# Transposed 16-bit operand of a gate-up-down layer: split row-wise and turned by DMA, where TensorE turned it and the split followed; with five smaller changes of order

### What is the reference?

```python
# layer 1 (x: 2048 x 512)
x_hat = fft(x) + cumsum(conj(fft(x @ Wq)) * fft(x @ Wk) * fft(x @ Wv), axis=-2)
t_args = conj(fft(x @ Ws)) * x_hat
h = relu(concat(t_args.real, t_args.imag) @ W1 + b1) @ W2 + b2
x_hat = x_hat + fft(x @ Wt) * complex(h) - fft(x @ Ws) * t_args
x = layernorm(x + real(ifft(x_hat)))
# layer 2 (I = 1408; weights: 4-bit values times a scale per group of 128 inputs)
gate_up = x @ w_gu.T
h = silu(gate_up[:, :1408]) * gate_up[:, 1408:]
y = h @ w_down.T
x = layernorm(x + y / sqrt(mean(y * y) + 1e-6))
```

### Which lines change?

For the second to fourth tile of phase C the rows are loaded early into a free buffer as they lie. While the tile before is worked, ScalarE and VectorE split them, row-wise, to a high and a low 16-bit part, one row block after each of blocks 2 and 3 and two after block 4. Eight DMA transposes per tile, issued by SyncE, write these parts turned into an operand buffer, of which there are now two, used in turn. TensorE waits for them before the tile's first product and no longer transposes between tiles. The accumulators of gate and up alternate across tiles too, and the loops over the tiles of phase C are written out.

The five changes of order: the first weight chunk is loaded ahead of the transform matrix, which comes in two halves, and ScalarE and VectorE split that matrix after the chunk's first high part and the first low part; VectorE makes the low part of phase B's second hidden block in the middle of its last work of phase A; the silu of block 0 goes ahead of the first parts of block 1; the high part of the last block goes behind the next tile's first parts; GpSimd's last spectral step goes from beside block 6 to beside block 7. After the tile of phase C that closes layer 2 the residual is read from the rows' buffer.

```diff
-POOL_C = {1: Z_SHARED[1:2], 2: Z_SHARED[2:5], 3: Z_SHARED[5:6], 5: Z_SHARED[6:9], 6: Z_SHARED[9:]}
-BETWEEN = (2, 5, 6)
+POOL_C = {1: Z_SHARED[1:2], 2: Z_SHARED[2:5], 3: Z_SHARED[5:6], 5: Z_SHARED[6:9], 6: Z_SHARED[9:11], 7: Z_SHARED[11:]}
+BETWEEN = (2, 5, 6, 7)
...
 DVE_C_END = ["stat3", "aggr3"]
+SPLIT_AT = {2: (0,), 3: (1,), 4: (2, 3)}
...
-        def acc(j, i):
-            return praw[:, i, j % 2]
+        def acc(t, j, i):
+            return praw[:, i, (j + t) % 2]
+
+        free_slot = b_slot(2 * NI + 3)
+        rows = raw_of_slots[free_slot // EARLY][:, free_slot % EARLY:free_slot % EARLY + 2].rearrange(
+            "q s h n -> q (s h) n")
+        split_rows = gu16[:, free_slot + 2:free_slot + 4]
+        x16_odd = gu16[:, free_slot + 4:free_slot + 6]
+
+        def operand_c(t):
+            return x16_odd if t % 2 else x16
 
         def hid_c(j):
...
-            sp.dma_start(dft_raw, dft).then_inc(ld_dft, 16)
-            for k in range(KT):
+            sp.dma_start(raw(0)[:, 0], wT[0, :, 0]).then_inc(ld_chunk[0], 16)
+            for k in range(KH):
+                sp.dma_start(dft_raw[:, k], dft[:, k]).then_inc(ld_dft[k], 16)
+            for k in range(1, KT):
                 sp.dma_start(raw(0)[:, k], wT[0, :, k]).then_inc(ld_chunk[k], 16)
             for w in (1, 2):
...
             sp.wait_ge(pe_b, PB.at(NT - 1, "tr3"))
             load_ug(NT - 1, 0)
+
+            def load_rows(t):
+                sp.dma_start(rows, x1_d[bass.ds(t, 1)].rearrange("a s q n -> (a q) s n")).then_inc(ld_rows, 16)
+
+            def turn_rows(t):
+                for s in range(KT):
+                    sp.wait_ge(dve_c, VC.at(t - 1, f"xl{s}"))
+                    for l in range(2):
+                        sp.dma_start_transpose(operand_c(t)[:, l, :, s * P:(s + 1) * P], split_rows[:, l, s]
+                                               ).then_inc(ld_turned, 16)
+
+            sp.wait_ge(pe_b, PB.at(NT - 1, f"w2_{NH - 1}"))
+            load_rows(1)
             sp.wait_ge(dve_b, VB.at(NT, Z_MADE[0]))
             load_ug(NT - 1, 1)
-            sp.wait_ge(pool_b, GB.at(NT, "zu_i1"))
-            sp.wait_ge(dve_b, VB.at(NT, Z_MADE[1]))
-            load_x1(1)
+            turn_rows(1)
+            load_rows(2)
 
...
-            with sp.Fori(1, NT - 1) as t:
-                sp.wait_ge(pe_c, PC.at(t - 1, "tr3"))
-                load_x1(t + 1)
+            for t in range(1, NT - 1):
+                sp.wait_ge(pe_c, PC.at(t - 1, f"up{NI - 1}_{KT - 1}"))
+                turn_rows(t + 1)
+                if t + 2 < NT:
+                    load_rows(t + 2)
                 c_tile(t)
...
-                pool.wait_ge(act_c, AC.at(t, f"hi{j}"))
+                pool.wait_ge(act_c, AC.at(t + j // (NI - 1), f"hi{j}"))
...
+                        if i == 0:
+                            transform_hi(p)
 
...
+                if j == 1:
+                    silu(t, 0, first)
                 if j < NI:
                     first_part(t, j, first)
                 if not first and j == 2:
                     y_out(t, 3)
 
             def after_gate(t, j, first):
-                if 1 <= j < NI:
+                if 2 <= j < NI:
                     silu(t, j - 1, first)
...
 
+            def row_hi(t, rs):
+                act.wait_ge(ld_rows, 16 * (t + 1))
+                if t:
+                    act.wait_ge(ld_turned, 32 * KT * t)
+                for s in rs:
+                    nc.scalar.activation(split_rows[:, 0, s], rows[:, s], ACT.Copy, scale=X_SCALE
+                                         ).then_inc(act_c, AC.step(f"xh{s}"))
+
             def ffn(t, first, start):
 
                 for j in range(start, NI + 1):
-                    if j > start:
-                        before_gate(t, j, first)
+                    before_gate(t, j, first)
                     after_gate(t, j, first)
...
+                    if t < NT - 1 and j in SPLIT_AT:
+                        row_hi(t, SPLIT_AT[j])
+
+            def last_block_and_next(t):
+                silu(t, NI - 1, t == 0)
+                before_gate(t + 1, 0, False)
+                hidden_hi(t, NI - 1, t == 0)
 
             act.wait_ge(gu_scaled, 1)
...
-            before_gate(0, 0, True)
             ffn(0, True, 0)
-            next_from_ring(0, True)
-            before_gate(1, 0, False)
+            last_block_and_next(0)
             row_deviations((KT - 1,))
             back_to_silu(2)
             act.wait_ge(warmed, 3)
-            ffn_head(1, TURN, 1)
-            with act.Fori(1, NT - 1) as t:
-                ffn(t, False, TURN)
-                next_from_ring(t, False)
-                ffn_head(t + 1, TURN)
-            ffn(NT - 1, False, TURN)
...
 
-            for k in range(KH):
+            def transform_lo(k):
                 dve.wait_ge(f_hi, k + 1)
                 tt(w_out(X_, 1, k), quad(dft_raw[:, k]), w_out(X_, 0, k).bitcast(F32), ALU.subtract).then_inc(f_lo, 1)
+
             weight_sum(0, 0)
             weight_dif(0, 0)
             for i in range(KT):
-                if i + 1 < KT:
-                    weight_sum(0, i + 1)
-                weight_lo(0, 0, i)
-                weight_lo(0, 1, i)
+                if i:
+                    if i + 1 < KT:
+                        weight_sum(0, i + 1)
+                    weight_lo(0, 0, i)
+                    weight_lo(0, 1, i)
+                else:
+                    weight_lo(0, 0, 0)
+                    transform_lo(0)
+                    transform_lo(1)
+                    weight_sum(0, 1)
+                    weight_lo(0, 1, 0)
                 if i + 1 < KT:
...
                 tt(W[2], W[5], W[2], ALU.mult).then_inc(dve_a, did("u_r"))
+                if (t, p) == (NT - 1, 1):
+                    hidden_lo(0, 1)
...
+                    if t < NT - 1:
+                        row_lo(t, SPLIT_AT.get(j, ()))
...
-            def next_from_ring(t):
-                transposed_lo(lambda k: NBANK // 2 + k, act_c, lambda n: AC.at(t, n), VC, dve_c)
+            def row_lo(t, rs):
+                for s in rs:
+                    dve.wait_ge(act_c, AC.at(t, f"xh{s}"))
+                    stt(split_rows[:, 1, s], rows[:, s], X_SCALE, split_rows[:, 0, s], ALU.mult, ALU.subtract
+                        ).then_inc(dve_c, VC.step(f"xl{s}"))
 
             dve.wait_ge(gu_scaled, 1)
             ffn(0, True)
-            next_from_ring(0)
             extra(NT, DVE_C_END, True)
-            for t in range(1, NT - 1):
+            for t in range(1, NT):
                 ffn(t, False)
-                next_from_ring(t)
-            ffn(NT - 1, False)
             half, h = halves[0], hid_c(NI - 1)
             dve.wait_ge(end_silu, 1)
             dve.wait_ge(dve_c, VC.at(NT - 1, f"up{NI - 1}_3"))
...
+                    if (w, k, p) == (0, 0, 0):
+                        pe.wait_ge(f_lo, h + 1)
                     x = [wbuf(w)[:, l, 2 * p + h, k * P:(k + 1) * P] for l in range(2)]
                     f0 = a_slot(X_, p, 0)
                     f = [arena[:, f0:f0 + 2, l, h * P:(h + 1) * P] for l in range(2)]
                     mm = product(ps[:, n % NBANK, p * HALF:(p + 1) * HALF], x, f, h == 0, h == 1)
                 return mm
 
-            pe.wait_ge(f_lo, KH)
             for k in range(KT):
...
                     bank_free(t, (name, j, g), first)
-                    if j == 0 and i == 0:
-                        pe.wait_ge(*((dve_b, VB.at(NT - 1, f"rlo{g}")) if first else (dve_c, VC.at(t - 1, f"rlo{g}"))))
+                    if first and j == 0 and i == 0:
+                        pe.wait_ge(dve_b, VB.at(NT - 1, f"rlo{g}"))
+                    elif (j, g, i) == (0, 0, 0):
+                        pe.wait_ge(ld_turned, 32 * KT * t)
                     w = gu16[:, gu_slot(j), i, g * P:(g + 1) * P]
                     o = ps[:, bank[first][name, j, g]]
-                    x_h, x_l = x16[:, 0, g], x16[:, 1, g]
+                    x_h, x_l = operand_c(t)[:, 0, g], operand_c(t)[:, 1, g]
                     nc.tensor.matmul(o, w, x_h, start=True, stop=False)
                     nc.tensor.matmul(o, w, x_l, start=False, stop=True).then_inc(pe_c, PC.step(f"{name}{j}_{g}"))
...
-                for k in () if last else range(KT):
-                    if k == 0:
-                        pe.wait_ge(ld_stage, t * 16 + 16 * (2 * NT + 2))
-                    pe.wait_ge(*left(t, ring[first][k - 4]))
-                    transpose(k, NBANK // 2 + k, pe_c, PC)
...
-            with pe.Fori(1, NT - 1) as t:
+            for t in range(1, NT - 1):
```

More of the change, by code:

```diff
@@ L49 @@
 FP8_BITS = -0x71717172
-TURN = 2
 WARM_UP = 14
@@ L205, in c_names @@
             pe += [f"prev{j}_{g}"] if j < 2 else []
+            act += ["silu0"] if (j, g) == (1, 0) else []
             to = act if g == 0 else dve
             to += [f"gate{j}_{g}", f"up{j}_{g}"]
+            act += [f"hi{NI - 1}"] if (j, g) == (0, 0) else []
             dve += ["rstd", "norm0", "norm1"] if (j, g) == (NI - 2, 3) else []
```

(68 more changed lines are left out.)

### Where does the old version spend its time?

How to read it: one execution, slowest core, us unless ns; L and a number is a source line. 1 busy time by engine, 2 the same in 40 slices (tenths; PEclk the granted TensorE clock), 3 DMA queues, 4 the chain that set the end, 5 groups by cost and what they waited for, 6 DMA issues and landing times. The chain is left out here.

```text
span 950.7 us, 12895 instructions
## 1 busy us (share of the span) xinstructions
PE 933.6 (98%) x4334; PEld 702.2 (74%) x4334; DVE 647.0 (68%) x1119; ACT 417.2 (44%) x710; POOL 216.2 (23%) x183
## 2 busy tenths in 40 slices
PE   8999999999999999999999999999999999999996
PEld 6988888888887888888888888885566555555553
DVE  7978888988977566122321256668878698698697
ACT  5623233232244444322622254545437546546546
POOL 1400000001210001700270000003856343343343
PEclk9999999999999999999999999999999999999998
DMA  7122121025875001110211021112111201201102
GB/s 292 71 107 111 67 95 44 38 111 168 273 265 195 17 1 45 45 45 1 88 44 44 0 89 61 51 53 89 45 45 46 89 1 46 87 0 49 41 0 90
DMA packets 26593, 72.48 MB, mean 76 GB/s; under 512 B 2864, under 2 KB 5808, under 8 KB 25520
## 3 DMA queue, kind: packets, MB, share of 16 engines
q1 hardware_dynamic: 21936, 55.10, 16.2%
q0 software_dynamic: 4608, 16.78, 5.0%
HBM read 50.90 MB, written 20.97 MB: 76 GB/s over the span
## 5 line engine op out<-in xcount | busy, mean ns | idle before, releaser
L1567 DVE SCALAR_TENSOR_TENSOR praw<-ps,gus,praw 128x512 f32<-128x512 f32 x264 | 184.5, 746 | 45.2 <-PE ps L1896 41.6
L1244 DVE TENSOR_TENSOR hid<-act_h,hid 128x512 fp32r<-128x512 f32 x64 | 45.4, 709 | 181.7 <-ACT hid L837 181.5
L1717 PE MATMUL ps<-rhs,arena 128*128 128x512 f32 x416 | 162.1, 390 | 0.0
L1718 PE MATMUL ps<-rhs,arena 128*128 128x512 f32 x416 | 162.0, 389 | 0.0
L1719 PE MATMUL ps<-rhs,arena 128*128 128x512 f32 x416 | 161.9, 389 | 0.0
L1895 PE MATMUL ps<-x,gu 128*128 128x512 f16 x352 | 135.3, 384 | 0.6 <-DVE x L1469 0.4
L1896 PE MATMUL ps<-x,gu 128*128 128x512 f16 x352 | 133.4, 379 | 0.0
L831 ACT ACTIVATE act_h<-ps,consts 128x512 f32<-128x512 f32 x64 | 44.1, 689 | 197.1 <-PE ps L1719 191.1
L812 ACT ACTIVATE ev<-ps 128x512 f32<-128x512 f32 x96 | 56.9, 599 | 142.1 <-PE ps L1719 117.6
L1717 PE MATMUL ps<-arena 128*128 128x512 f32 (+1 forms) x224 | 113.9, 509 | 4.0 <-DVE arena L1171 2.6
L701 POOL TENSOR_TENSOR act_h<-act_h,praw 128x512 f32<-128x512 f32 x43 | 55.4, 1289 | 267.3 <-ACT act_h L984 260.9
(11 more groups left out here) (214 smaller groups left out, 1681.6 us busy)
## 6 DMA issues: line engine op xcount, KB each, us to landing
raw_w<-w_d POOLq DMA_DIRECT2D x32, 512.0 KB, 5.4
stage<-xT_d SPq DMA_DIRECT2D x4, 1024.0 KB, 4.8
spill_t<-wrk SPq DMA_DIRECT2D x8, 512.0 KB, 3.1
spill_g<-ev SPq DMA_DIRECT2D x8, 512.0 KB, 3.7
spill_u<-wrk SPq DMA_DIRECT2D x8, 512.0 KB, 2.6
stage<-spill_t SPq DMA_DIRECT2D x4, 1024.0 KB, 6.0
stage<-spill_u SPq DMA_DIRECT2D x8, 512.0 KB, 3.7
stage<-spill_g SPq DMA_DIRECT2D x8, 512.0 KB, 4.5
```

Of the source, the lines that this page charges most:

```text
L1244: tt(hid[:, j % 2, 1], act_h[:, :], hid[:, j % 2, 0].bitcast(F32), ALU.subtract).then_inc(dve_b, VB.step(f"lo{j}"))
L1567: stt(acc(j, i), ps[:, bank[first][name, j, g]], gus[:, 2 * j + i, g:g + 1], acc(j, i), ALU.mult, ALU.add).then_inc(dve_c, VC.step(f"{name ...
L1717: nc.tensor.matmul(o, w_h, x_h, start=first, stop=False)
L1718: nc.tensor.matmul(o, w_h, x_l, start=False, stop=False)
```

### How fast was the old version?

| | us |
|---|---|
| median of 3 runs (lowest, highest) | 952.09 (952.03, 952.39) |
| the profiled execution, its time | 952.49 |
| the profiled execution, its span | 950.7 |
| PE busy (share of the span) | 933.6 (98%) |
| DVE busy | 647.0 (68%) |
| ACT busy | 417.2 (44%) |
| POOL busy | 216.2 (23%) |
| 869 to 935 us, within the last tile: PE, DVE, ACT, POOL busy of 66.0 | 65.98, 53.16, 35.77, 25.86 |
| first gate product of the third and of the fourth tile of phase C, start | 795.32, 866.72 |
| load of 1024 KB of rows from memory, issue to landing (median) | 6.4 |

### What was expected?

TensorE was taken to bound the kernel, busy 933.6 of 950.7 us. Turns 6.6, phase B's entry 1.5, start 1.5 and other order changes 0.2 sum to 9.8 us: 952.1 - 9.8 = 942.3 us, range 940.0 to 946.0.

### What happened to the run time?

Faster: a run takes 0.72% less time than it did.

The changed kernel took 945.16 us (median of 4, 944.66 to 945.71), the kernel before 952.06 us beside it: ratio 0.9928, 95% interval 0.9914 to 0.9943, so 6.9 us less. A second set of runs of the same changed kernel gave 945.11 us. The profiled execution took 944.66 us (span 942.9 us), 7.8 us less than the profiled one before.

The account below looks back on a forecast made before the run.

Parts of the forecast that it names:

- the main step: Turns between tiles of phase C: without 16 transposes each saves 2.1 us, about 0.1 more behind it; three make 6.6 us.
- The deadline of the DMA transposes: Phase C: last part made after block 4 of 11, some 35 of 71 us remain; a 1024 KB load took 6.4 us.
- The danger that the prediction named: Phase C turns: slow transposes hold up stores and residual loads, TensorE waits some 5 us per turn: 956 us; slower 0.06.
- The wait at the entry to phase B: Entry to phase B: the 1.6 us wait for the hidden low part should vanish, made about 2 us earlier: 1.5 us.
- The start: Kernel start: with the first weight chunk first, TensorE's first product begins about 2 us earlier, may wait later: 1.5 us.
- its early products run at the low clock: Kernel start: TensorE's early products run at the low clock, a reason to count 1.5 of about 2 us.
- VectorE 53.2 of 66 us: Fourth tile of phase C: VectorE's busy time, given beside the claim that the split costs the same elements.
- costs the same elements as before: Phase C: the split costs ScalarE and VectorE the same elements, now from on-chip rows during the tile; no time priced.
- The other changes of order: Changes of order besides the start and phase B's hidden low part: 0.2 us together.

### Why was the prediction right, and where its sum was too large?

The measured change is -6.9 us; the forecast was -9.8 us, to 942.3 us, in a range that reached to 946.0 us. The result lies 0.8 us inside the upper end of the range: the main step held, while the sum was 2.9 us too large.

**The main cause.** TensorE bounds the kernel, and the 48 transposes of 128x128 left its queue. With them put back unread, while the operand still came by DMA, the kernel took 949.9 us against 945.1 us, 4.8 us more. In its trace the three turns (the steps from one tile of phase C to the next) cost 5.5 us, and 1.0 us came back in the second tile, where a wait on GpSimd vanished. Setting the start of each product in the changed kernel against the same one before, the three turns gave 2.2 us each, 6.6 us. The prediction had put each at 2.1 us, and 0.1 us behind it; that step was right. The 1.1 us between 6.6 and 5.5 us are what is left for the operand's old path, in which ScalarE and VectorE wrote it from PSUM after the transposes; that path was not put back by itself.

**The deadline of the DMA transposes** was said to be loose. It was: 2.5 us from issue to landing for 128 KB, issued over 30 us ahead of their readers. The Trainium skill, in "Advanced Engine Details and Errata", section "X-Bar Transpose (TRN2)", calls transposing DMAs as fast as ordinary ones; the trace agrees for this size, since five loads of 128 KB of weight words took 2.2 us to land in it. In the queue that issued them they were slower, 1.3 us each, which the 31 us hid. The danger that the prediction named, transposes of several us each that hold up the queue and bring the operand late, did not come about.

**The wait at the entry to phase B** for the hidden low part, which VectorE now makes earlier, was priced at 1.5 us. It gave 1.7 us in the trace, and with the low part put back to its old place the kernel took 946.4 us, 1.3 us more. Right.

**The start was the step that failed.** The prediction said that TensorE's first product would begin about 2 us earlier, as the first weight chunk is loaded and worked ahead of the transform matrix, and kept 1.5 us of it. The first product did come 1.75 us earlier (7.29 against 9.04 us), but the first product of the second weight only 0.52 us earlier (16.17 against 16.69 us). What sets the pace there is VectorE, which makes sums, differences and low parts of all four chunks and then of the second weight without much of a gap: it began at 5.02 instead of 5.65 us and needed 7.5 instead of 7.4 us. A wait of TensorE became a later wait of TensorE (1.9 us at 16.17 us). That its early products run at the low clock did not come about there: around 10 us, products of 256 columns started every 0.21 us in the kernel before (granted 0.50 of full speed, the level of 1.2 GHz, after 2.4 us of idleness) and every 0.12 us in the changed one (granted 1.00, 2.4 GHz, after 1.1 us). In three of six traces with the new order the low clock came later instead, as told below. With only the start's order put back, the first product of the second weight came at 15.76 us and the kernel took 944.2 us, 0.9 us less than the changed kernel. In its trace 0.7 us of lead grew in phase C, where TensorE ran at a slightly faster pace that the start does not explain. So the term of 1.5 us is at best 0.5 us and perhaps nothing.

**A give-back was not foreseen.** While TensorE transposed, GpSimd had 2.2 us to catch up. After the first tile of phase C it makes three row norms in one go, 6.2 us; without the transposes they end too late for the second tile's first block, and 0.9 to 1.0 us is lost. With two of the three norms moved behind that block TensorE's wait on GpSimd (0.7 us) vanished, the down product came 0.95 us earlier, and the kernel took 942.9 us. The prediction looked only at whether the engines had room on average (VectorE 53.2 of 66 us), not at who used the time of the turn that was taken away.

**The split "costs the same elements as before"** is true for the second and third tile, where no time was lost beside it. In the first tile VectorE also works on the spectra of layer 1, and there 1.9 us were lost, 1.6 us of them beside and behind the splits and 0.3 us ahead of them. Moving two of the four splits of each tile a block later left the time as it was (945.2 us): 0.7 us came at the old place and 0.5 us went at the new one, so the loss moved with the splits. That it would be gone without them in that tile was not tested. The other changes of order, put at 0.2 us, made up for it: 1.3 us at that tile's first down product, where the silu of block 0 now goes ahead and a wait of 1.0 us is gone, and 0.6 us where a spectral step of GpSimd moved and a wait of 0.3 us on GpSimd is gone. These two causes are argued from their places in the traces; neither was undone by itself. The tile came out at about zero.

The sum, by the traces of the two kernels: 0.5 (start) + 1.7 (phase B) + 0 (first tile) + 6.6 (turns) - 1.0 (norms) = 7.8 us. The medians differ by 6.9 us, 0.9 us less. The profiled execution of before was 0.4 us above its median and that of the changed kernel 0.5 us below. A second trace of the changed kernel shows a possible part of these 0.9 us, a loss that is there in some executions only: after TensorE's idle 1.8 us it ran at 1.2 GHz from about 17.3 us on for some 3 us, and 0.6 us of it stayed to the end. Three of the six traces with the new order of the start have this stretch; how many of the executions without a trace have it is not known.

### What carries over to other kernels?

Work that leaves the bounding engine's queue pays by its full length where nothing else has to be ready in that time. So look at each place for what the others did in it: here a burst of GpSimd, harmless before, took back 1.0 us of one turn's 2.2 us. At a start, follow the engine that feeds every stage up to the second or third one, not the first instruction of the bounding engine: 1.75 us of earlier start left 0.5 us. An average room of 20% on an engine says nothing of a stage where it also has other work.

### What did the runs show of the hardware?

- The same groups of seven matmuls of phase C took TensorE 1.573 us each in six traces (the kernel before, the changed one twice, and three experiments) and in 1.567 us in two, one of which changes only GpSimd's program. Over the last three tiles that is 0.7 us. In both traces of the changed kernel it was the same. Changes of this size can't be priced by one build against another. The cause is open.
- Beside GpSimd, VectorE can take 2.6 times as long for a split of 128x512 from on-chip rows: 1.78 us against a median of 0.68 us, while GpSimd's own product took 1.79 instead of 1.28 us. It happened to one of the twelve splits of the changed kernel's trace:

```profile
662.50 1.79 POOL L696 TENSOR_TENSOR wrk<-stage,wrk 128x512 f32<-128x512 f32 x1
663.06 1.78 DVE L1684 SCALAR_TENSOR_TENSOR gu<-raw_w,gu 128x512 f16<-128x512 f32 x1
```

  The Trainium skill, in "SBUF — State Buffer", section "SBUF: two separate sides", names an exclusive lock on a port pair that these two engines share, for a VectorE operation with two on-chip inputs against a GpSimd operation that reads on-chip memory too: the one that starts second waits for the first. That fits here, since GpSimd's ran until 664.29 us and the split, which had started inside it, until 664.84 us. The old split read PSUM, so the change adds such meetings; how much of the first tile's loss is theirs was not measured.
